# Cross-attention steps: keys projected in front of the first value group, another order of the maxima on VectorE, and two low parts exchanged between GpSimd and VectorE

**Profiler page.** One profiled execution on the slowest core, in us unless ns is written; L12 is line 12 of the kernel. 1 busy time (PEld: TensorE's weight loads), 2 busy tenths in 40 slices (PEclk: granted clock), 3 DMA queues, 4 the chain that ended last, 5 costly groups with the idle time before them and its releaser, 6 DMA issues.

```text
span 478.9 us, 11925 instructions; the slowest of 8 cores (477.1 to 478.9 us)
## 1 busy us (share of the span) xinstructions
PE 450.1 (94%) x4726; PEld 388.7 (81%) x4726; DVE 343.1 (72%) x501; ACT 333.4 (70%) x485; POOL 331.3 (69%) x356
## 2 busy tenths in 40 slices
PE   7899999999889999999999999999999999999997
PEld 7789998877678887878787888888787878787787
DVE  3797778876777867776777767677768777676435
ACT  3588887766666777677777767777777777776773
POOL 4458989374968667775879996875778484954561
PEclk9999999999999999999999999999999999999999
DMA  7946003300000000000000000000000000000000
GB/s 163 200 93 98 1 1 94 95 3 1 1 0 3 1 2 1 2 2 1 1 1 1 1 1 3 1 1 1 1 1 1 1 2 1 2 2 1 1 1 22
DMA packets 15793, 9.79 MB, mean 20 GB/s; under 512 B 11260, under 2 KB 14460, under 8 KB 15740
## 3 DMA queue, kind: packets, MB, share of 16 engines
q1 hardware_dynamic: 15308, 8.90, 9.1%
q10 hardware_dynamic: 432, 0.14, 0.2%
HBM read 8.77 MB, written 0.26 MB: 19 GB/s over the span
## 4 chain that ended last, share of the span: by engine, by line
PE 75%; DVE 14%; issue 5%; ACT 4%; DMA 1%; POOL 0%; DVEq 0%; POOLq 0%
PE psO L693 20%; PE psA L623 7%; PE psB L623 7%; PE psM L693 5%; PE psS L567 5%; DVE mx L1268 4%; DVE K2L L1253 4%; PE psB L721 3%; PE psS L731 3%; PE psB L534 3%; ACT K2H L1043 3%; PE psA L534 3%; PE psA L598 2%; DVE osb L1326 2%; DVE osb L1324 2%
## 5 line engine op out<-in xcount | busy, mean ns | idle before, releaser
L1781 POOL TENSOR_TENSOR XL<-XF,XH 124x1024 fp32r<-124x1024 f32 x64 | 153.2, 2397 | 41.9 <-ACT XH L1099 41.5
L1268 DVE TENSOR_REDUCE mx<-psS 128x2 f32<-128x804 f32 x125 | 124.2, 994 | 65.2 <-PE psS L567 65.2
L693 PE MATMUL psO<-XH,cvH 64*97 64x512 f32 x208 | 68.1, 401 | 10.3 <-DVE osb L1326 10.3
L1098 ACT ACTIVATE XF<-psA 124x1024 f32<-124x1024 f32 (+1 forms) x56 | 54.0, 965 | 30.8 <-PE psA L623 30.7
L1314 DVE TENSOR_TENSOR XL<-XF,XH 124x1024 fp32r<-124x1024 f32 (+1 forms) x48 | 64.4, 1370 | 13.8 <-ACT XH L1099 13.8
L1098 ACT ACTIVATE XF<-psB 124x1024 f32<-124x1024 f32 (+1 forms) x56 | 54.0, 965 | 28.7 <-PE psB L623 28.7
L693 PE MATMUL psM<-XH,cvH 60*97 60x512 f32 (+1 forms) x208 | 68.6, 403 | 0.0
L693 PE MATMUL psM<-XL,cvH 60*97 60x512 f32 (+1 forms) x208 | 66.1, 391 | 0.0
L693 PE MATMUL psO<-XL,cvH 64*97 64x512 f32 x208 | 66.1, 391 | 0.0
L693 PE MATMUL psM<-XH,cvL 60*96 60x512 f32 (+1 forms) x208 | 66.1, 391 | 0.0
L693 PE MATMUL psO<-XH,cvL 64*96 64x512 f32 x208 | 65.9, 390 | 0.0
(11 more groups left out here) (253 smaller groups left out, 1252.5 us busy)
## 6 DMA issues: line engine op xcount, KB each, us to landing
c_in<-in_ctxN SPq DMA_DIRECT2D x2, 558.0 KB
wvo<-in_wo SPq DMA_DIRECT2D x1, 512.0 KB, 11.8
raw_a<-in_wo SPq DMA_DIRECT2D x2, 256.0 KB, 8.1
raw_b<-in_wqT SPq DMA_DIRECT2D x2, 256.0 KB, 5.4
raw_b<-in_wkT SPq DMA_DIRECT2D x4, 128.0 KB, 4.3
raw_b<-in_wkT SPq DMA_DIRECT2D x8, 64.0 KB, 3.4
wqk<-in_wp SPq DMA_DIRECT2D x1, 512.0 KB, 6.2
cA_in<-in_ctxT SPq DMA_DIRECT2D x2, 200.5 KB
```

The source lines that it names most:

```text
L693: done = mm(bank[0:w, :].rearrange("p (h q) -> p h q", h=2), v[r, k, 0:w], tile_of(probs, r, i), start=first and g == 0 and i == 0, stop=l ...
L1098: nc.scalar.activation(group_of(XF[b], g), src, ACT.Exp).then_inc(f.exp_done, 1)
L1268: nc.vector.tensor_reduce(mx[:, :, :].rearrange("p (h t) c -> p h t c", h=2)[:, :, c % NT, c // NT], halves(max_bank(s, c))[:, :, 0:SW], A ...
L1781: nc.gpsimd.tensor_tensor(lo, full, f32(hi), ALU.subtract).then_inc(f.pp_rdy, 1)
```

**Starting point.**

- time, median of 3 runs: 481.16 us (480.69 to 481.68)
- the profiled execution: 480.99 us, span 478.9 us on the slowest core (477.1 to 478.9)
- granted TensorE clock: 1.0 on all 8 cores
- TensorE busy: 450.1 us, 94%
- VectorE, ScalarE, GpSimd busy: 72%, 70%, 69%
- chain that ended last: PE 75%, DVE 14%, issue 5%, ACT 4%

**Task.**

```python
def _attn(x, ctx, Wq, Wk, Wv, Wo, bo):        # HEADS = 16, DHEAD = 64
    q = (x @ Wq).reshape(b, n, HEADS, DHEAD)  # n = 256, DIM = 128
    k = (ctx @ Wk).reshape(b, m, HEADS, DHEAD)
    v = (ctx @ Wv).reshape(b, m, HEADS, DHEAD)
    sim = jnp.einsum('bihd,bjhd->bhij', q, k) * scale
    attn = jax.nn.softmax(sim, axis=-1)
    out = jnp.einsum('bhij,bjhd->bihd', attn, v).reshape(b, n, INNER)
    return out @ Wo + bo

h = _ln(x, g1, be1); x = _attn(h, h, Wq1, Wk1, Wv1, Wo1, bo1) + x
h = _ln(x, g2, be2); x = _attn(h, context, Wq2, Wk2, Wv2, Wo2, bo2) + x
h = _ln(x, g3, be3); y = h @ Wp + bp
a, gate = (y[..., :FF_HID], y[..., FF_HID:])
x = a * jax.nn.gelu(gate, approximate=False) @ W2 + b2 + x
```

**Modification.** In every cross step the second half of the next step's keys is projected ahead of value group 0, where it stood behind it (step 0 had it ahead before). The chunk whose maxima are number 3 moves from behind the keys and value group 0 to the middle of value group 0, between the matmuls with XH and those with XL. VectorE takes the maxima number 3 ahead of the low part of the keys, where it took them behind it. GpSimd computes the low part of group 2 instead of that of group 3, and ahead of its staging of weights; VectorE computes that of group 3 instead of that of group 2, behind the maxima number 4 and ahead of number 5.

```diff
--- before.py
+++ after.py
@@ -246,9 +246,9 @@
         assert len(f2.groups[-1]) == 1 and SC == 4 and SW == JW
 
         ff = FeedForward(sem)
-        maxima_at = {"V5": 0, "S1": 1, "S2": 2, "K1": 3, "V1": 4, "V2": 5, "S5": 6, "V3": 7}
+        maxima_at = {"V5": 0, "S1": 1, "S2": 2, "V0": 3, "V1": 4, "V2": 5, "S5": 6, "V3": 7}
         assert sorted(maxima_at.values()) == list(range(f2.C)) and f2.G == 7
-        POOLED, OWN = (0, 1, 3, 4), (2, 5, 6)
+        POOLED, OWN = (0, 1, 2, 4), (3, 5, 6)
 
         THIRD = (HALF + 2) // 3
         THIRD += THIRD % 2
@@ -861,13 +861,13 @@
                     maxima("S1")
                     project_k(f, 1, 1)
                     maxima("S2")
-                    values(f, s, 0)
                 else:
                     maxima("S2")
-                    values(f, s, 0)
                     if more:
                         project_k(f, s + 1, 1)
-                maxima("K1")
+                values_high(f, s, 0)
+                maxima("V0")
+                values_low(f, s, 0)
                 score_tiles(f, s, 3)
                 if not more:
                     side_products(f, s)
@@ -1475,10 +1475,9 @@
                     prepare_xn(f, 1)
                 if s == PREPF + 1:
                     ff_norm(0)
-                cross_low(f, s, 2)
+                maxima(3)
                 if more:
                     key_low(f, s + 1, 1)
-                maxima(3)
                 if s == 0:
                     prepare_stats(f, 1)
                     prepare_moments(f, 1)
@@ -1486,7 +1485,9 @@
                     ff_stats_of(0)
                 if not more:
                     denominators(f, s - 1)
-                maxima(4, 5, 6, 7)
+                maxima(4)
+                cross_low(f, s, 3)
+                maxima(5, 6, 7)
                 if more:
                     join_max(f, s + 1)
                 if more:
@@ -1852,12 +1853,12 @@
                     add_products(f, s - 2)
                 cross_low(f, s, 0)
                 cross_low(f, s, 1)
+                cross_low(f, s, 2)
                 if s == PREPC:
                     split_keys(f, 1, 1)
                 if s + 2 < NS:
                     stage_k(f, s + 2)
                     stage_q(f, s + 2)
-                cross_low(f, s, 3)
                 cross_low(f, s, 4)
                 if s == 0:
                     norm_factor(f, 1)
```

**Outcome.** The edit saved 2.8% of the run time.

The changed kernel takes 467.66 us (median of 4, the lowest 467.43) against 481.42 us before, a ratio of 0.9715 (95% interval 0.9698 to 0.9732): 13.8 us less. One of the four runs, at 484.52 us, fell in a state of the chip in which some cores have a lower clock; it is not in the ratio. The prediction was 470.7 us, between 465.5 and 477.5.

A forecast was written before the change was run, and what follows sets the result against it. TensorE, 94% busy, was taken to bound the cross steps. The terms, 0.7 + 0.5 - 0.45 = 0.75 us a step, 10.5 us in 14 full steps, gave 470.7 us, range 465.5 to 477.5.

The forecast's parts named there:

- First term: Ahead of value group 0: the key projection fills the wait for osb, so TensorE restarts about 0.7 us earlier a step.
- Second term: Ahead of chunk 4: maxima 3 come three microseconds earlier, chunk 4 should find psS free; about 0.5 us a step won.
- Third term: Ahead of chunk 6: VectorE's low part of group 3 makes a new wait of about 0.3 us, 0.45 in the sum.
- GpSimd's exchange has slack and costs nothing: Low parts of groups 2 and 3 swapped between GpSimd and VectorE: GpSimd has slack, so no cost a step.
- The rival story: Low part of group 3 holds VectorE's queue 1.78 us, delaying chunks 6, 7 and turned maxima: 485 us; chance of slower 0.06.

**Why the prediction was right, and where its terms were off.**

**The main cause.** The kernel went from 481.4 to 467.7 us because TensorE, 94% busy and then 96%, lost two waits for VectorE in nearly every one of 15 cross-attention steps: 0.68 us for the two moves of the finished output, filled with a key projection of 0.94 us that needs none of them, and 0.34 us for maxima that stood behind the low part of the keys in VectorE's queue. Each wait also made the first matmul behind it some 0.2 us slower. (A chunk, below, is a rough product of scores whose row maxima VectorE takes before the next chunk may start; chunks 0 to 7 stand between the score groups and value groups of a step.) Putting the keys ahead alone took 474.95 us (6.3 us less), changing only VectorE's order 474.87 us (6.4 us less), and exchanging only the low parts of two groups between GpSimd and VectorE 481.18 us (nothing). The whole change without the exchange took 471.95 us (9.3 us less): the two reorderings, with the chunk moved into value group 0, make two thirds of the gain, and the exchange adds 4.3 us once they are there. The prediction named the two waits, their length, and what fills the first one.

**First term: 0.7 us a step for the keys.** The forecast was that TensorE restarts 0.7 us earlier. From the chunk ahead of the wait to score group 3 an ordinary step got 0.58 us shorter. The rest went where it was half seen: TensorE now idles 0.13 us, most likely until ScalarE leaves the keys' buffer, and the projection behind that takes 1.19 us instead of 0.94.

**Second term: 0.5 us a step for the maxima.** From score group 3 to score group 4 it measured 0.64 us. The 0.34 us of waiting was in the sum; its restart (0.45 us for a chunk that otherwise takes 0.18) had been put too low.

**Third term: 0.45 us a step given back. This step failed.** The forecast was that VectorE's low part, now between maxima 4 and 5, would hold up chunk 6. There was no such wait. The price of the low part was taken from a row of 1.78 us, where it ran beside a GpSimd subtraction; in its new place GpSimd has only short instructions, and it took 1.22 us:

```profile
316.43 1.22 DVE L1314 TENSOR_TENSOR XL<-XF,XH 124x1024 fp32r<-124x1024 f32 x1
317.57 1.00 DVE L1268 TENSOR_REDUCE mx<-psS 128x2 f32<-128x804 f32 x1
```

```profile
318.72 0.41 PE L567 MATMUL psS<-K2H,qH 64*128 64x402 f32 x2
```

The maxima end at 318.57 and chunk 6 starts at 318.72, with 0.15 us to spare. TensorE's side of the sum, 3.5 us from chunk 4 to chunk 6, came out, though by two errors: it left out chunk 5 (0.18 us) and priced the value group at 1.6 us, with a slow restart in it that this one does not have. With one more instruction of 1.90 us on GpSimd in that place the low part took 1.50 us and the step 0.2 us more. An estimate from these two: at 1.78 us the step would be 0.2 + 0.28 = about 0.5 us longer, which is what was forecast. So the logic of the term held and the duration in it belonged to other neighbours.

**"GpSimd's exchange has slack and costs nothing": half right, and it hid effects of both signs.** For the groups it is true; in the changed kernel TensorE never waits for a low part of GpSimd's in the cross steps. But what it does to VectorE was left out. It helped: with the whole change except the exchange the kernel took 471.95 us, 4.3 us more. In an ordinary step (step 4) that is 0.38 us, as VectorE's low part of 1.79 us then stood ahead of the maxima and of K2L (the low part of the keys), and score group 4 waits for K2L's buffer. In step 0 it is 0.92 us, and in step 6, where GpSimd without the exchange is late by 0.79 us, 1.15 us. And it hurt in steps 1 and 11, where VectorE normalises 128x128 twice between maxima 2 and 3. Beside GpSimd's back-to-back subtractions these two instructions took 3.66 us instead of 1.53, TensorE waited 0.77 us for the maxima and 0.45 us for K2L, and both steps got 0.6 us longer instead of 1.1 shorter. With only these norms moved to the end of VectorE's queue the kernel took 464.95 us, 2.7 us less.

**The sum.** Forecast: 14 steps of 0.75 us, 10.5 us. Measured: 12 steps of 1.11 us, 1.14 us from step 0, which was not counted, and 1.23 us lost in two steps; with 0.25 us outside the steps, 13.5 us between the spans. The gain of step 0 comes from the exchange, which alone made it 1.57 us shorter (the whole change without the exchange: 0.22 us). That the total came near is in part luck, because errors of both signs stood in it: a give-back of 0.45 us a step that did not come, and two bad steps that were not seen. The rival story, that the low part would delay the chunks and turned maxima by 1.5 us a step, fails on the same row of 1.22 us: in the ordinary steps between 200 and 440 us no chunk waited for maxima any more.

**What to carry to other kernels.**

When a saturated engine waits for another at a fixed place in each step, look for work of the next step that needs neither that result nor its buffer, and take out of the slow engine's queue whatever stands ahead of the result without need; two such moves were worth 6.3 and 6.4 us here, each alone. Price a VectorE instruction with both inputs in SBUF, or a scaling of SBUF data, by a row with the same neighbour on GpSimd, not by any row of its shape: moving it can change its length by half or more. After such a change look through the steps that are not ordinary; two of fifteen held some 2.7 us that the others did not show.

**What the runs showed of the hardware.**

VectorE and GpSimd hold each other up, and the end of the other's instruction shows in the times. In the kernel before, VectorE's low part began at 320.22 while GpSimd's subtraction ran from 318.53 for 2.39 us, to 320.92; VectorE ended at 322.00, 1.08 us behind it. With the added GpSimd instruction, which ended at 323.69, VectorE ended at 324.77, again 1.08 us behind. Where no subtraction of 124x1024 ran on GpSimd it took 1.22 us. It works the other way as well: GpSimd's cast of 128x128 takes 0.31 us, and took 1.29 us beside the low part of 1.78 us; its two subtractions for wkE took 0.99 us before, and 1.87 us beside the low part of 1.22 us. The two normalisations of step 11, 3.66 us long, ended at 354.41 and 356.78, each 0.1 us behind one of GpSimd's two subtractions.

```profile
318.53 2.39 POOL L1781 TENSOR_TENSOR XL<-XF,XH 124x1024 fp32r<-124x1024 f32 x1 [0.19 <-ACT XH L1099]
320.86 1.29 POOL L1650 CAST wkH<-w2raw 128x128 fp32r<-128x128 f32 x1
```

```profile
314.93 0.31 POOL L1651 CAST wkH<-w2raw 128x128 fp32r<-128x128 f32 x1
...
316.10 1.87 POOL L1697 TENSOR_TENSOR wkE<-w2raw,wkE 32x128 fp32r<-32x128 f32 x2
```

(GpSimd's timeline, before and after.) The copy of the keys' low part, which has one input in PSUM, took 0.97 to 0.99 us in these steps whatever GpSimd did, and the maxima 0.98 to 1.00. The Trainium skill, "SBUF — State Buffer", section "Who interferes with whom", says that a VectorE instruction with two SBUF inputs contends with a GpSimd instruction that reads SBUF, that `tensor_scalar` can do so in its two-port modes, and that the later one blocks fully instead of sharing. The traces here agree, with 1.22 against 1.78 us for a low part, and for the two normalisations with 0.68 us at the end of VectorE's queue, 1.53 us in the kernel before and 3.66 us in the changed one. That the normalisations run in a two-port mode is not shown by a trace.
